# Causal attention: the mask of the first scores added by VectorE in PSUM, not by matmuls of TensorE

### What is the reference?

```python
q = (x @ wq).reshape(b, s, H, HD)
k = (x @ wk).reshape(b, s, H, HD)
v = (x @ wv).reshape(b, s, H, HD)
q = _apply_rotary(q, cos, sin)
k = _apply_rotary(k, cos, sin)
scores = jnp.einsum('bqhd,bkhd->bhqk', q, k) * scale
scores = jnp.where(causal[None, None], scores, jnp.finfo(scores.dtype).min)
probs = jax.nn.softmax(scores, axis=-1)
out = jnp.einsum('bhqk,bkhd->bqhd', probs, v).reshape(b, s, d)
return out @ wo
```

### Which lines change?

In causal attention the first scores get no mask matmul. VectorE waits for a tile, adds `maskS` in place to its last 128 columns of each head (one instruction for all heads of the tile, the mask repeated over the heads), waits for that add by a new semaphore, and then reduces. The second scores keep their mask matmuls. Two semaphores around the scan's exponential become one that is counted up twice.

```diff
@@ class Signals
-        self.a_exp = sem("a_exp")
-        self.alog_held = sem("alog_held")
+        self.decay_rates = sem("decay_rates")
@@ class Attention
         self.scored = sem("att_scored")
+        self.masked = sem("att_masked")
         self.maxed = sem("att_maxed")
@@ attend_tensor, scores(u)
                 mm = pe.matmul(bank[:, at], a.q(GRP * hg + g)[0:a.rows[0]][:, qt * P:(qt + 1) * P],
-                               a.k(GRP * hg + g)[0:a.rows[0]][:, 0:tile.width], start=True, stop=not a.causal)
-                if a.causal:
-                    mm = pe.matmul(bank[:, at.stop - P:at.stop], m.identb[:, :], m.maskS[:, :],
-                                   start=False, stop=True)
+                               a.k(GRP * hg + g)[0:a.rows[0]][:, 0:tile.width], start=True, stop=True)
         mm.then_inc(a.scored, 1)
@@ attend_vector, maximum(u)
         dve.wait_ge(a.scored, u + 1)
+        if a.causal:
+            diagonal = scores[:, :, tile.width - P:tile.width]
+            dve.tensor_tensor(diagonal, diagonal, m.maskS[:, :].unsqueeze(1).to_broadcast([P, tile.heads, P]),
+                              ALU.add).then_inc(a.masked, 1)
+            dve.wait_ge(a.masked, u + 1)
         dve.tensor_reduce(m.mx[:, hg % 2, v:v + a.pair * tile.heads], scores, AX.X, ALU.max).then_inc(a.maxed, 1)
@@ decay_rates_vector
-    dve.tensor_scalar(m.alog, m.alog, 84.0, None, ALU.min).then_inc(s.alog_held, 1)
-    dve.wait_ge(s.a_exp, 1)
+    dve.tensor_scalar(m.alog, m.alog, 84.0, None, ALU.min).then_inc(s.decay_rates, 1)
+    dve.wait_ge(s.decay_rates, 2)
@@ decay_rates_scalar
-    act.wait_ge(s.alog_held, 1)
-    act.activation(m.A[:, :, :], m.alog, ACT.Exp).then_inc(s.a_exp, 1)
+    act.wait_ge(s.decay_rates, 1)
+    act.activation(m.A[:, :, :], m.alog, ACT.Exp).then_inc(s.decay_rates, 1)
```

### Where does the old version spend its time?

One profiled execution on the slowest core, in us unless ns is written; L12 is line 12 of the kernel. 1 busy time (PEld: TensorE's weight loads), 2 busy tenths in 40 slices (PEclk: granted clock), 3 DMA queues, 4 the chain that ended last, 5 costly groups with the idle time before them and its releaser, 6 DMA issues.

```text
span 3638.3 us, 46029 instructions
## 1 busy us (share of the span) xinstructions
PE 3296.9 (91%) x17108; PEld 1661.9 (46%) x17152; DVE 2321.1 (64%) x3061; ACT 1654.6 (45%) x3015; POOL 1094.1 (30%) x828
## 2 busy tenths in 40 slices
PE   7989899999798999999789899997898997999999
PEld 3532336554323366544233565442335653444544
DVE  4558479856383699572736994737459955364554
ACT  1526367525254575243544762434537623352533
POOL 0079238610201287102001882010007830101010
PEclk8999999999989999999999999998999998998989
DMA  6020011040200110312000102220001122203020
GB/s 199 28 82 2 1 36 35 5 142 21 84 1 1 36 36 1 121 45 74 11 1 8 46 18 96 70 75 11 1 1 35 35 63 68 69 15 82 13 59 13
DMA packets 138677, 158.08 MB, mean 43 GB/s; under 512 B 49886, under 2 KB 99802, under 8 KB 138330
## 3 DMA queue, kind: packets, MB, share of 16 engines
q1 hardware_dynamic: 138457, 155.09, 13.6%
HBM read 101.43 MB, written 11.27 MB: 31 GB/s over the span
## 4 chain that ended last, share of the span: by engine, by line
PE 74%; DVE 8%; ACT 7%; issue 5%; DMA 4%; SPq 2%; ACTq 0%; POOL 0%; DVEq 0%; POOLq 0%
PE banks L653 8%; PE banks L636 7%; PE banks L604 6%; PE banks L1340 6%; PE banks L1350 5%; PE banks L1116 4%; DVE row_max L709 4%; DMA arena<-in_wo 3%; PE banks L1268 3%; PE banks L1255 3%; PE banks L957 3%; PE banks L811 3%; ACT arena L772 2%; PE banks L424 2%; PE banks L1106 2%
## 5 line engine op out<-in xcount | busy, mean ns | idle before, releaser
L772 ACT ACTIVATE arena<-banks 128x512 f32<-128x512 f32 (+1 forms) x1216 | 651.9, 577 | 573.4 <-PE banks L639 354.9
L709 DVE TENSOR_REDUCE row_max<-banks 128x1 f32<-128x384 f32 (+4 forms) x960 | 739.5, 792 | 234.8 <-PE banks L607 146.9
L403 POOL TENSOR_SCALAR ln_rstd<-ln_mean_var 128x1 f32<-128x1 f32 x112 | 42.3, 378 | 1945.3 <-DVE ln_mean_var L359 1945.3
L604 PE MATMUL banks<-arena 96*128 96x128 bf16 (+2 forms) x1504 | 474.7, 365 | 99.0 <-DVE arena L1013 40.0
L1503 POOL TENSOR_TENSOR arena<-arena 128x1024 f32<-128x1024 f32 x204 | 477.4, 2360 | 133.2 <-PE banks L1350 93.5
L636 PE MATMUL banks<-arena 128*128 128x512 bf16 (+4 forms) x1524 | 450.1, 336 | 39.4 <-ACT arena L772 21.7
L1459 ACT ACTIVATE banks<-arena,A 128x511 f32<-128x511 f32 x512 | 330.5, 679 | 60.1 <-DVE arena L1558 50.4
L604 PEld LDWEIGHTS banks<-arena 96*128 96x128 bf16 (+1 forms) x1536 | 146.7, 103 | 397.1 <-DVE row_max L709 219.0
L653 PE MATMUL banks<-arena 128*32 128x512 f32 (+3 forms) x3072 | 326.5, 498 | 0.9
L434 ACT ACTIVATE xT<-banks 128x512 f32<-128x512 f32 x144 | 84.9, 597 | 476.6 <-PE banks L415 476.6
L1340 PE MATMUL banks<-arena 128*128 128x128 f32 x2048 | 258.8, 280 | 45.4 <-ACT arena L1441 45.4
(11 more groups left out here) (204 smaller groups left out, 5082.9 us busy)
## 6 DMA issues: line engine op xcount, KB each, us to landing
arena<-arena SPq DMA_DIRECT2D x312, 128.0 KB
arena<-state_rows SPq DMA_DIRECT2D x48, 512.0 KB, 3.8
arena<-in_W_inT SPq DMA_DIRECT2D x8, 2048.0 KB, 10.8
arena<-in_W_outT SPq DMA_DIRECT2D x4, 2048.0 KB, 10.9
arena<-in_x SPq DMA_DIRECT2D x4, 1024.0 KB, 6.2
arena<-in_wq SPq DMA_DIRECT2D x4, 1024.0 KB, 5.6
arena<-in_wk SPq DMA_DIRECT2D x4, 1024.0 KB, 9.1
arena<-in_wv SPq DMA_DIRECT2D x4, 1024.0 KB, 11.4
```

The lines of the kernel that those rows point to most:

```text
L604: mm = pe.matmul(bank[:, at], a.q(GRP * hg + g)[0:a.rows[0]][:, qt * P:(qt + 1) * P], a.k(GRP * hg + g)[0:a.rows[0]][:, 0:tile.width], sta ...
L709: dve.tensor_reduce(m.mx[:, hg % 2, v:v + a.pair * tile.heads], scores, AX.X, ALU.max).then_inc(a.maxed, 1)
L772: act.activation(a.probs[:, i % SLOTS, tile.all()], m.bank[:, a.second_bank(i), tile.all()], ACT.Exp, scale=a.scale).then_inc(a.exped, 1)
```

### How fast was the old version?

| what | value |
|---|---|
| time, median of 3 runs | 3638.4 us (3636.19 to 3640.46) |
| the profiled execution, time / span | 3640.08 us / 3638.3 us |
| TensorE (PE) busy | 3296.9 us, 91% |
| VectorE (DVE) busy | 2321.1 us, 64% |
| ScalarE (ACT) busy | 1654.6 us, 45% |
| GpSimd (POOL) busy | 1094.1 us, 30% |
| granted TensorE clock, mean | 0.956 |

### Faster or slower?

Change in run time: +5.4%.

| | before | after |
|---|---|---|
| time, median | 3637.3 us (3634.07 to 3640.46) | 3835.39 us (3829.13 to 3844.05) |
| profiled execution, time / span | 3640.08 / 3638.3 us | 3829.13 / 3827.3 us |
| TensorE busy | 3296.9 us | 3326.7 us |
| VectorE busy | 2321.1 us | 2550.7 us |
| granted TensorE clock, mean | 0.956 | 0.935 |

The ratio is 1.0544, 95% interval 1.0529 to 1.0558: 198 us slower.

What follows compares the result with a forecast made beforehand. VectorE was to replace TensorE as the limit of a causal group: 12.0 us of work plus 0.9 us idle, 12.9 us, 2.4 us more than before; over 64 groups 154 us, giving 3790 us, range 3725 to 3880 us.

Steps and rivals of the forecast that it cites:

- The removal: Causal attentions, TensorE: 16 mask matmuls fewer a group, 0.06 us each, relieve it of about 1.0 us, alone a 9.5 us period.
- The adds: Causal attentions, VectorE: eleven adds a group, 3.8 us in all, plus 0.4 us of chained gaps, bringing VectorE to 12.0 us.
- The idle time left: VectorE in a causal group: of 2.7 us idle, 0.9 us stays because TensorE works in order, giving 12.9 us.
- The clock: TensorE in the causal groups: the prediction has no term for a change of its granted clock.
- the sum: Causal group: VectorE's 7.80 + 3.8 + 0.4 = 12.0 us, with 0.9 us idle a period of 12.9 us.
- The limit by sums: Causal group: VectorE's 12.0 us exceeds the 10.5 us period before, so VectorE takes over from TensorE as the limit.
- The merged semaphores: One small step of the first pass: merging the semaphores changes nothing.
- The strongest way to the other side: Causal groups: adds cost 2.2 us, no chaining or idle, 10.0 us a group, about 3607 us; faster 0.03, within 0.2% 0.03.

### Why the range held, and which step was missing

The main cause of the slower kernel is the eleven adds that VectorE makes in each group of four heads: without them and without the mask matmuls of the first scores the kernel took 3606.17 us, with them 3835.39 us. The eight causal attentions have eight groups each, and so 56 intervals between the ends of two groups. Of the 189 us between the two profiled spans, about 100 us are the adds, net of TensorE's relief, in these intervals (10.43 us on average before, 12.22 us after if each is taken as short as the trace has it in its place), about 69 us a lower TensorE clock that followed from the adds, and about 20 us lie outside those intervals.

- The removal. The prediction took 1.0 us a group off TensorE, to 9.5 us. With the mask of the first scores left out altogether a group lasted 9.87 us, so 0.62 us came back, and 32 us in all. Mis-sized, but of the right kind: TensorE was the pace of these groups before.
- The adds. It priced them at 0.70, 0.42 and 0.285 us, from a 256-column operation and the slope of the reduction, and the hand-over at 0.04 us. Measured: 0.693, 0.422, 0.291 and 0.03 us. VectorE needed 11.46 us busy with about 0.4 us of hand-overs, against 12.0 us. This step was right, and with it the sign.
- The idle time left. VectorE had idled 2.7 us a group, and the prediction let 0.9 us of that stay, for a group of 12.9 us. At full clock VectorE waited 0.5 us for TensorE, and the group lasted 12.48 us. Mis-sized, on the high side.
- The clock. It is the step that was missing: the sum took TensorE to run as fast as before. TensorE, now waiting for VectorE, had its clock taken to 0.51 for some microseconds (2.28 us busy of 3.80 before that), then made its value matmuls in 1.94 us instead of 1.06 us, and VectorE waited 2.02 us for the next scores. Groups of 14.0 and 15.4 us stood beside groups of 12.48 us with the same VectorE work, 31 of the 40 later intervals (the last five of the seven in each attention) ran below full clock, where none had before, and the mean of all 56 was 13.45 us, over the 12.9 us of the sum. With the mask matmuls put back on TensorE beside the adds, so with more work, the clock was 1.00 in all 40, the long groups were gone, and the kernel took 3780.15 us instead of 3835.39 us.
- The limit by sums. "12.0 is over 10.5, so VectorE takes over" gave the right answer here, but the rule behind it does not hold. With adds for the three wide tiles alone (those that hold four or two heads; the others kept the mask matmul) VectorE was busy 9.19 us and TensorE 10.52 us, and the group lasted 11.81 us at full clock; the kernel took 3746.18 us. With adds for the eight tiles of one head alone, which are 2.3 us of work, it took 3675.18 us, with 10.99 us a group. What counts is where in the group an engine is behind. The reason is argued and not shown by a run: the first scores have two banks, which keep the two engines within two tiles of each other.
- The merged semaphores. The prediction gave them nothing. The trace agrees: VectorE's wait for the exponential was 0.4 us, once, in both kernels. They were not run alone.

The strongest way to the other side, cheap adds that leave no idle time, did not occur, since an add has a fixed part: 0.291 us for 128 columns, where the slope of 1.06 ns a column gives 0.136 us.

That the time lay inside the range is in part luck. Without the 69 us the kernel would have taken about 3766 us (an estimate, 3835 - 69), 24 us under the 3790 us that were forecast; with them it came out 45 us over. The upper part of the range, up to 3880 us, had been given to idle time of VectorE, and the clock filled it.

What stays open: the 69 us are the excess of the long intervals, and the run with both masks confirms 55 us of it net of its own 0.29 us a group (0.29 x 56 = 16 us, together 71 us). Why the clock fell in one group and not in the next, with the same waits, no run shows. Whether another filling of TensorE's waits would hold the clock more cheaply was not tried.

### What carries over to other kernels?

Do not compare two engines by their sums over a stage when they hand over through two buffers: go through the stage part by part, and put extra work on an engine only where the trace shows it waiting. Work taken from TensorE so that it waits for another engine can cost a second time, by the clock; look at the granted clock of the stretch, not at its mean over the kernel. A matmul that seems superfluous may be cheaper than the wait that would stand in its place.

### What did the runs show of the hardware?

In the kernel with all adds on VectorE, TensorE's granted clock fell to 0.50 or 0.51 within groups (those of 14.01 and 15.42 us) in which its matmuls waited for VectorE 2.2 us in all and never over 1.1 us at a time. A group that kept 1.00 had the same 2.2 us of waits, at most 1.0 us, and TensorE busy 10.30 us of 12.48 us. Of the 40 later intervals (the last five in each causal attention) it was lower in 31, and in none before the change.

The busy time of a group did not tell whether the clock would fall. With the mask matmuls put back beside the adds TensorE was busy 11.15 us of 12.77 us, and the clock was lower in none of the 40; with adds for the tiles of four and two heads alone it was busy 10.52 us of 11.81 us, a larger share, in the groups at full clock, and the clock was lower in 23 of the 40.

The low clock did not last equally long either: about 3.5 us in the group of 14.01 us, about twice that in the next one, with TensorE busy nearly all of the time. A mean clock of 0.935 against 0.956 hardly shows any of this; in every kernel here, the first interval of each causal attention ran at 0.50 to 0.56.
